# Graph network: gathers in the message steps wait only for their records and their buffer

## The diff under test

Before its first and its ninth gather of a tile, GpSimd waited for `s_t`: for the first, all outer products of the tile two before had to be done, for the ninth, also half of those of the tile before. Both waits go, and the semaphore increment behind each. The waits for the records and for the copy of the tile four before, in the same buffer, stay.

```diff
                                 pool.wait_ge(s_hb, n0 + j + 1)
                                 hold(pool)
                                 for u in range(J3):
-                                    if u % (J3 // 2) == 0 and not (first and j < 2):
-                                        pool.wait_ge(s_t, n0 * NB + (j * NB + NB + (NB // 2 if u else 0)))
-                                        hold(pool)
                                     pool.indirect_dma_start(
                                         out=hb[j][:, u, :], out_offset=None, in_=ht,
                                         in_offset=bass.IndirectOffsetOnAxis(ap=rec[j][:, u, W_DST:W_DST + 1].bitcast(I32), axis=0)
```

## What the kernel has to compute

```python
# 12500 nodes of 32 features, 400000 edges with 16 attributes each
h = relu(layernorm(x))
for _ in range(4):                                   # message steps
    edge_mats = (attr @ W_bond + b_bond).reshape(-1, 32, 32)
    msg = einsum('eij,ej->ei', edge_mats, h[dst])    # gather rows of h
    agg = segment_sum(msg, src, num_segments=12500)
    h = gru_cell(agg, h, W_ih, W_hh, b_ih, b_hh)
x = x + h
h = relu(layernorm(x))                               # then one convolution
norm = rsqrt_deg[src] * weight * rsqrt_deg[dst]      # by degrees of dst, 0 where none
x = x + segment_sum(h[src] * norm[:, None], dst, num_segments=12500)
```

## Baseline

| | |
|---|---|
| time, median of 3 runs | 31210.38 us (31199.09 to 31214.26) |
| profiled execution, its time | 31203.81 us |
| its span | 31202.0 us |
| PE / weight loads busy | 47% / 36% |
| DVE / ACT busy | 28% / 31% |
| POOL busy | 65% |
| instructions | 298259 |

### Its profile

How to read it: one execution, slowest core, us unless ns; L and a number is a source line. 1 busy time by engine, 2 the same in 40 slices (tenths; PEclk the granted TensorE clock), 3 DMA queues, 4 the chain that set the end, 5 groups by cost and what they waited for, 6 DMA issues and landing times. The chain is left out here.

```text
span 31202.0 us, 298259 instructions
## 1 busy us (share of the span) xinstructions
PE 14565.3 (47%) x72221; PEld 11298.2 (36%) x72222; DVE 8805.4 (28%) x35126; ACT 9769.8 (31%) x27567; POOL 20132.0 (65%) x21002
## 2 busy tenths in 40 slices
PE   3389999544444444444444444444444400000079
PEld 3366666433333333333333333333333300000079
DVE  8889999511111111111111111111111110000034
ACT  9877878422222222222222222222222200000000
POOL 0077777677777677777677777677777667777710
PEclk6555555577777677777677777677777755555555
DMA  3000000111111111111111111111111111111111
GB/s 140 1 14 16 16 16 16 23 26 27 26 27 26 25 27 26 27 27 27 25 27 26 27 26 27 25 27 26 27 26 27 25 41 42 43 42 42 38 34 40
DMA packets 1766515, 932.08 MB, mean 30 GB/s; under 512 B 1175189, under 2 KB 1669316, under 8 KB 1757636
## 3 DMA queue, kind: packets, MB, share of 16 engines
q0 software_dynamic: 671776, 322.48, 6.6%
q1 hardware_dynamic: 523940, 533.80, 5.9%
q10 hardware_dynamic: 570240, 70.85, 1.5%
HBM read 650.58 MB, written 280.42 MB: 30 GB/s over the span
## 5 line engine op out<-in xcount | busy, mean ns | idle before, releaser
L954 POOL DMA_INDIRECT h_rows<-h_table,rec x13824 | 13075.0, 946 | 5483.3 <-issue 4085.5
L1090 PE MATMUL outer<-a_masked,h_by_quarter 128*128 128x136 f32 x27648 | 5108.2, 359 | 10348.1 <-ACT h_by_quarter L1130 10148.6
L1090 PEld LDWEIGHTS outer<-a_masked,h_by_quarter 128*128 128x128 f32 x27648 | 4848.9, 262 | 10667.2 <-issue 10420.3
L987 DVE TENSOR_TENSOR a_masked<-rec,gates 128x2176 f32<-128x2176 f32 x864 | 2091.7, 2421 | 15998.6 <-PE outer L1090 15977.6
L1143 ACT COPY outer_sums<-outer 128x272 f32<-128x272 f32 x6912 | 2598.0, 388 | 6352.7 <-PE outer L1090 6171.2
L1130 ACT COPY h_by_quarter<-h_rows 32x512 f32<-32x512 f32 x3456 | 2125.8, 615 | 7212.8 <-DMA h_rows<-h_table,rec 7177.4
L1361 POOL DMA_INDIRECT messages_by_bucket<-ms,ix x3456 | 3468.4, 1004 | 1074.6 <-issue 1053.4
L731 POOL DMA_INDIRECT edges_by_node<-row,place x3125 | 3003.6, 961 | 1221.9 <-issue 1221.9
L1067 PE MATMUL msg_psum<-outer_sums,w_bond_blocks 128*128 128x512 f32 x7344 | 3218.0, 596 | 2.2 <-ACT outer_sums L1143 2.2
L550 PE MATMUL plook<-next_free,ot_f 128*128 128x98 f32 x6250 | 2227.1, 460 | 0.0
L1067 PEld LDWEIGHTS msg_psum<-outer_sums,w_bond_blocks 128*128 128x128 f32 x7344 | 1413.8, 195 | 1668.5 <-issue 1668.5
(11 more groups left out here) (248 smaller groups left out, 20548.7 us busy)
## 6 DMA issues: line engine op xcount, KB each, us to landing
h_rows<-h_table,rec POOLq DMA_INDIRECT x13824, 2.3
rec<-edges_by_node SPq DMA_DIRECT2D x1080, 168.0 KB, 2.3
carry_flags<-carry_flags SPq DMA_DIRECT2D x270, 256.0 KB
chunk_sums<-scan_t ACTq DMA_DIRECT2D x864, 64.0 KB
g_of_rows<-g_of_every_chunk SPq DMA_DIRECT2D x216, 256.0 KB, 3.2
messages_by_bucket<-ms,ix POOLq DMA_INDIRECT x3456, 2.2
mr<-messages_by_bucket SPq DMA_DIRECT2D x202, 264.0 KB, 2.6
messages_by_bucket<-zeros SPq DMA_DIRECT2D x33, 1600.0 KB, 40.5
```

Of the source, the lines that this page charges most:

```text
L954: pool.indirect_dma_start(out=hb[j][:, u, :], out_offset=None, in_=ht, in_offset=bass.IndirectOffsetOnAxis(ap=rec[j][:, u, W_DST:W_DST + 1 ...
L987: dve.tensor_tensor(am[b][:], rec[j][:, :, 0:K1].unsqueeze(3).broadcast_to([P, J3, K1, CPT]), mask_ps.unsqueeze(1).unsqueeze(1).broadcast_ ...
L1090: last = pe.matmul(pt[g % RING][:, at:at + KC], hq[j % 2][:, u, :, :].rearrange("p q d -> p (q d)"), am[j % 2][:, u, :, :].rearrange("p k ...
```

## On the chip

Faster: a run takes 3.7% less time than it did.

The changed kernel takes 30062.19 us (median of 8 runs, 30060.09 to 30064.66) against 31209.3 us (median of 8 runs) of the kernel before in the same comparison: a ratio of 0.9633, 95% interval 0.9622 to 0.9643, or 1147 us less.

What follows compares the result with a forecast made beforehand. GpSimd's gathers were taken to bound the message steps. Removing the hold, 1117 us scaled from the stretch or 1080 us by groups, was taken as 1100 us off 31210 us: 30110 us, between 30010 and 30260.

Steps and rivals of the forecast that it cites:

- The pace: Message steps: GpSimd's 13824 gathers hold up ScalarE and TensorE; without the hold, about 1.25 us a gather.
- 704 us of waiting in one stretch: Gathers last waiting for an outer product: 364 of 8720, 816.8 us, less the usual 0.31 us each.
- 216 pauses of 5 us: Count by groups of four tiles: one hold of about 5 us per group, 1080 us in all.
- pauses once per loop pass: GpSimd's pauses once per loop pass, like those at each step's start, were to stay; no size given.
- a smaller danger: GpSimd's gathers: part of the 5 us turns up again as a wait for records or buffers.
- The other side: Freely running gathers issue or land 0.1 us slower: 1382 us more, about 31490 us; chance of slower 0.02.

## Review

### Why the prediction was right

**The main cause.** The gathers of the message steps set the pace, and in each group of four tiles one wait of GpSimd stopped them: before the first gather of the third tile it waited for all outer products of the first tile. That tile was late because TensorE weighs the previous group's sums, 14.8 us, in the middle of it. One such pause of about 5.2 us in 212 of 216 groups, 1099 us in all, made up nearly the whole loss of 1147 us. Put back alone into the changed kernel, that wait returned the whole time (31175.2 us, against 31174.4 us of the kernel before on the same chip); with every wait kept but the weighing cut to 8 of 17 matmuls, the kernel took 29989.06 us. So neither the waits as instructions nor the other work on the third tile cost the time, but the lateness that one of them passed on to the engine in front.

**The pace.** The prediction said that GpSimd is what the others wait for, and that a gather takes 1.25 us from one to the next. It holds: after the change 13824 gathers have 13042.9 us of work and 4333.6 us of gaps ahead of them, 1.257 us each with the starts of steps, and taking 9 of the 17 weighing matmuls from the changed kernel's TensorE moved the time by about 44 us only (29986.0 us, against an estimate of 30030 us for the changed kernel on that chip).

**The sum.** It took off 1100 us, from 704 us of waiting in one stretch, scaled to 1117 us (these figures give 1116), and from 216 pauses of 5 us, 1080 us. Counted gather by gather the long pauses were 1099 us, 212 of 5.2 us: in the second count, 216 for 212 and 5 for 5.2 us partly offset each other. The term left out is 47 us of short pauses one gather behind the long ones. The prediction expected pauses once per loop pass to stay; after the change none is left but at the starts of the steps, and the short ones, in every fifth group, came and went with the long ones. That is 1146 us in all against the 1147 us measured. An agreement to 1 us is partly luck, as the ratio's interval allows 1114 to 1180 us.

**What might have taken over.** Waits for buffers and records were called a smaller danger, since they concern the tile four back. After the change the gathers put down to buffers were four, with 1.2 us in all, the usual 0.3 us each, so GpSimd did not wait for a buffer. For records it waited 122.1 us in the whole execution, 122.8 us before, four times, all at the starts of steps.

**The other side.** The prediction named gathers that issue or land more slowly once nothing lets the queue drain. They issue no more slowly (943 ns each, 946 before). They land a little later: between 13000 and 14600 us, the time from the start of a tile's last gather to ScalarE's copy, where the copy waited for it, had a median of 2.41 to 2.42 us by tile before, and of 2.50 to 2.58 us after; with the one wait put back it was 2.40 to 2.45 us. That 0.1 us is delay, not rate, and the next gather doesn't wait for it: a gather of before landed 2.3 us after its issue while the next was issued 1.25 us after it. The Trainium skill, in "DMA: Bandwidth & Descriptors", section "Anatomy of one DMA", puts most of a transfer's fixed time of about 2 us down to waiting for completion, not setup. The trace fits that as far as it goes: of the 2.3 us, GpSimd was busy for 0.95 us; how the rest divides no run here shows.

**What the prediction didn't see.** A second wait stood behind the first. With only the wait ahead of the third tile's first gather removed, the kernel took 30372.82 us, 802 us less than the kernel before on that chip, since the wait ahead of the ninth gather then held GpSimd for 357 us in all. The change removed both at once, so the forecast was not hurt; a forecast for the one wait, made from the same rows, would have taken off 1100 us and come out some 300 us too low.

The Trainium skill, in "Perfetto Trace Analysis", section "Optimization Strategy", says to look for gaps on the engine that limits and for what ends them, and that a gap which repeats can mean too few buffers. The first half is the way that led to the number here. The second is a possibility that this case does not bear out: the gap came back every 85 to 88 us within a step, and the four buffers were enough as soon as the wait was gone.

### What to carry to other kernels

Look for the engine that everybody waits for, and count its idle time by place in the loop rather than by line: here 1712 waits on one line looked alike, and 212 of them, at one place, held 1099 of the 1146 us. When a wait is taken out, ask which wait ends next, because the trace shows only the one that came last; here three tenths of the gain (357 of 1146 us) would have stayed behind a wait that had never shown. A wait that stands for a buffer should ask for that buffer only, not for work that happens to come between.

### What the runs showed of the hardware

TensorE's granted clock was lower in the kernel that gave it less to do. Stretches of the changed kernel, first, and of the kernel before with the weighing cut to 8 of 17 matmuls, second (busy us and count of TensorE, its weight loads, VectorE, ScalarE and GpSimd, then granted clock, DMA share, GB/s):

```profile
13000.00:13400.00 400.00, 194.75 (x832) 148.01 (x831) 54.38 (x25) 111.60 (x245) 302.38 (x321) 0.74 0.14 28
```

```profile
13000.00:13400.00 400.00, 160.22 (x740) 134.83 (x740) 54.96 (x26) 111.66 (x245) 302.31 (x321) 0.69 0.14 28
```

TensorE was busy for 194.75 of 400 us in the first, at a mean granted clock of 0.74, and for 160.22 us in the second, at 0.69. Both are means over time at the two levels of 1.2 and 2.4 GHz. A matmul of the outer products took 370 ns instead of 360 in the whole execution. It cost nothing that shows here, as TensorE isn't what limits: the gathers of a step took 4313 to 4314 us in both.

The gathers' own time differs a little from one profiled execution to another: 946 ns in that of before, 943 ns in those of the changed kernel and of all four experiments, also in the one with the wait put back. Gathers and scatters that the change doesn't touch moved alike (961 to 958 ns for the records' scatter). So 13075.0 - 13042.9 = 32 us of the 1186 us between the two profiled spans isn't the change's; with the 1146 us of pauses it makes 1178 of the 1186 us.
